# The gate product of a selective scan, on GpSimd in place of VectorE

### Which function is being tuned?

```python
# x (8, 4096, 1024); D_INNER = 2048, N_STATE = 16
h = layernorm(x) * (1 + ca) + sa
u, res = split(layernorm(h) @ W_in + b_in)          # 2048 channels each
u = silu(conv4(u) + conv_b)
dt, Bm, Cm = split(u @ W_x)
delta = softplus(dt @ W_dt + b_dt)
# for each position t:
#   state = exp(delta_t * A) * state + (delta_t * u_t) * B_t      (2048 x 16 states)
#   y_t   = sum over the 16 states of state * C_t
y = y + u * D
y = y * silu(res)                                   # the gate
x = x + ga * (y @ W_out + b_out + h)
x = x + gb * quantized_ffn(layernorm(x) * (1 + cb) + sb)
```

### Which lines change?

The product of `r_yg` with the gate leaves VectorE's program, where it stood ahead of the injection at scan 4 of the next group, and is the last thing in GpSimd's turn 5, behind the product with C of scan 4, with the same waits and the same semaphore.

```diff
--- before.py
+++ after.py
@@ dve_program
-            if n == 4 and j >= 1:
-                dve.wait_ge(s_yv, j)
-                if j <= G:
-                    dve.wait_ge(s_gr[(j - 1) % 2], 16 * ((j - 1) // 2 + 1))
-                t = LENGTH[(j - 1) // G]
-                dve.tensor_tensor(r_yg[(j - 1) % 2][:, 0:t], r_yg[(j - 1) % 2][:, 0:t],
-                                  r_g[(j - 1) % 2][:, 3 * t:4 * t], OP.mult).then_inc(s_yg, 1)
@@ pool_program, behind the product with C
+            j, n = divmod(u, NS)
+            if n == 5 and j >= 1:
+                pool.wait_ge(s_yv, j)
+                if j <= G:
+                    pool.wait_ge(s_gr[(j - 1) % 2], 16 * ((j - 1) // 2 + 1))
+                t = LENGTH[(j - 1) // G]
+                pool.tensor_tensor(r_yg[(j - 1) % 2][:, 0:t], r_yg[(j - 1) % 2][:, 0:t],
+                                   r_g[(j - 1) % 2][:, 3 * t:4 * t], OP.mult).then_inc(s_yg, 1)
```

### What did one profiled run look like?

One profiled execution on the slowest core, in us unless ns is written; L12 is line 12 of the kernel. 1 busy time (PEld: TensorE's weight loads), 2 busy tenths in 40 slices (PEclk: granted clock), 3 DMA queues, 4 the chain that ended last, 5 costly groups with the idle time before them and its releaser, 6 DMA issues.

```text
span 4131.0 us, 54145 instructions; the slowest of 8 cores (4104.9 to 4131.0 us)
## 1 busy us (share of the span) xinstructions
PE 2802.0 (68%) x11536; PEld 1072.2 (26%) x11536; DVE 3510.1 (85%) x3351; ACT 2606.0 (63%) x3459; POOL 2660.3 (64%) x2383
## 2 busy tenths in 40 slices
PE   2556748357466347467688786957569687796969
PEld 1212213022022113122233232313124233342424
DVE  3259988698998899899999999999999999999930
ACT  2467776776867576766684756655757484766733
POOL 1047675576766776776787887776778787665610
PEclk7767869578587569678789897979779888897989
DMA  9443456544444835633445354733335436354545
GB/s 168 141 115 123 154 151 177 161 134 149 154 149 149 181 110 169 185 109 112 150 128 186 101 163 122 224 107 118 123 117 160 156 113 199 113 147 148 154 139 158
DMA packets 254303, 600.47 MB, mean 145 GB/s; under 512 B 24832, under 2 KB 127840, under 8 KB 245792
## 3 DMA queue, kind: packets, MB, share of 16 engines
q1 hardware_dynamic: 243280, 571.12, 44.6%
q0 software_dynamic: 10704, 25.90, 4.2%
HBM read 490.43 MB, written 140.77 MB: 153 GB/s over the span
## 4 chain that ended last, share of the span: by engine, by line
PE 30%; issue 25%; DVE 19%; ACT 14%; DMA 6%; POOL 2%; SPq 2%; DVEq 1%; ACTq 0%; POOLq 0%
DVE b_h L1255 11%; PE ps_w L1485 9%; ACT ps_dA L937 5%; DVE r_bt L1222 4%; PE ps_w L1459 4%; PE ps_w L1499 4%; PE ps_y L1528 3%; PE ps_w L1414 3%; PE ps_w L1408 2%; POOL r_tmp L1603 2%; DMA r_w<-wout_bf 2%; ACT b_u L846 1%; ACT b_s L850 1%; DMA b_u<-xs 1%; ACT r_yg L953 1%
## 5 line engine op out<-in xcount | busy, mean ns | idle before, releaser
L1603 POOL TENSOR_TENSOR r_tmp<-b_h,b_C 128x1024 bf16<-128x1024 f32 (+1 forms) x1280 | 2224.0, 1737 | 854.9 <-DVE r_bt L1222 783.7
L1255 DVE TENSOR_TENSOR_SCAN b_h<-ps_dA,st_h,r_bt 128x1024 f32<-128x1024 f32 (+1 forms) x1280 | 2451.5, 1915 | 176.7 <-ACT ps_dA L937 142.5
L937 ACT ACTIVATE ps_dA<-r_g,c_A 128x1024 f32<-128x1024 bf16 (+1 forms) x1280 | 1205.8, 943 | 707.6 <-DVE b_h L1255 701.0
L1528 PE MATMUL ps_y<-r_tmp,c_eye 128*128 128x512 bf16 x2048 | 789.9, 455 | 751.5 <-POOL r_tmp L1603 610.3
L1222 DVE TENSOR_TENSOR r_bt<-r_g,b_B 128x1024 bf16<-128x1024 bf16 (+1 forms) x1280 | 753.0, 588 | 4.6 <-DMA r_g<-g_hbm 4.4
L1599 POOL COPY st_h<-b_h 128x1 f32<-128x1 f32 x1024 | 397.0, 388 | 415.0 <-DVE b_h L1255 331.1
L1485 PE MATMUL ps_w<-b_t,r_w 128*128 128x512 bf16 x2048 | 487.3, 388 | 20.7 <-ACT b_t L889 16.9
L1528 PEld LDWEIGHTS ps_y<-r_tmp,c_eye 128*128 128x128 bf16 x2048 | 182.6, 102 | 1206.6 <-issue 1099.6
L1499 PE MATMUL ps_w<-b_u,r_w 128*128 128x512 bf16 x2048 | 476.9, 382 | 0.0
L1408 PE MATMUL ps_w<-b_u,r_w 128*128 128x512 bf16 x896 | 233.7, 408 | 82.3 <-DVE b_s L1123 77.7
L1485 PEld LDWEIGHTS ps_w<-b_t,r_w 128*128 128x128 bf16 x2048 | 203.4, 100 | 275.7 <-issue 49.0
(11 more groups left out here) (175 smaller groups left out, 2638.6 us busy)
## 6 DMA issues: line engine op xcount, KB each, us to landing
r_w<-win_bf SPq DMA_DIRECT2D x112, 640.0 KB, 5.0
r_w<-w1q_bf SPq DMA_DIRECT2D x128, 512.0 KB, 4.0
r_w<-w2q_bf SPq DMA_DIRECT2D x128, 512.0 KB, 4.1
r_g<-g_hbm SPq DMA_DIRECT2D x48, 1024.0 KB, 6.0
g_hbm<-b_u SPq DMA_DIRECT2D x128, 256.0 KB, 2.7
r_w<-wout_bf SPq DMA_DIRECT2D x64, 512.0 KB, 4.3
b_u<-xs SPq DMA_DIRECT2D x32, 512.0 KB, 8.6
g_hbm<-b_u SPq DMA_DIRECT2D x32, 512.0 KB, 3.5
```

What stands on the lines that cost most here:

```text
L937: act.activation(ps_dA[u % 2][:, 0:t], r_g[j % 2][:, 0:t], AF.Exp, scale=c_A[:, g * NS + n:g * NS + n + 1]).then_inc(s_dA, 1)
L1255: dve.tensor_tensor_scan(r_h[u % 3][:, 0:t], ps_dA[u % 2][:, 0:t], r_bt[u % 3][:, 0:t], st_h[:, col:col + 1], op0=OP.mult, op1=OP.add).the ...
L1528: mm = pe.matmul(ps_y[:, hh * 512:(hh + 1) * 512], c_eye[:], r_tmp[v % 4][:, hh * 512:(hh + 1) * 512], start=(n == 0), stop=False)
L1603: pool.tensor_tensor(r_tmp[v % 4][:, 0:t], r_h[v % 3][:, 0:t], b_C16[:, o:o + t], OP.mult).then_inc(s_tmp, 1)
```

### How long did it take before?

| | |
|---|---|
| time, median of 3 | 4129.19 us (4123.83 to 4237.35) |
| the profiled execution, its own time | 4132.53 us |
| its span, slowest core | 4131.0 us (cores 4104.9 to 4131.0) |
| VectorE busy | 3510.1 us, 85% |
| GpSimd busy | 2660.3 us, 64% |
| ScalarE busy | 2606.0 us, 63% |
| TensorE matmul busy | 2802.0 us, 68% |
| VectorE waiting for ScalarE's exponential before a scan | 142.5 us, 106 times |
| GpSimd waiting for VectorE's injection before a product with C | 783.7 us, 689 times |
| the queue of SyncE waiting for the gate product before a load of `r_g` | 319.2 us, 29 times |

### What was predicted before the run?

VectorE was taken to bound the scan, most of the kernel. Stalls of 116 us less 45 saved gave +71 us, a third taken back left about +48: 4177 us, 1.2% slower, range 4125 to 4225.

### What happened to the run time?

The kernel now needs 1.9% more time.

| | before | after |
|---|---|---|
| ratio of the times, 95% interval | 1 | 1.0188 (1.0151 to 1.0226) |
| the profiled execution, its own time | 4132.53 us | 4202.16 us |
| its span, slowest core | 4131.0 us | 4200.4 us |
| VectorE busy | 3510.1 us, 85% | 3552.8 us, 85% |
| GpSimd busy | 2660.3 us, 64% | 2814.9 us, 67% |

The last row is a mean of the eight cores. The kernel became 1.9% slower: 0.0188 x 4127, the median of the kernel before over six executions, is 78 us.

What follows compares the result with a forecast made beforehand.

Steps and rivals of the forecast that it cites:

- VectorE bounds the scan, so its product is worth 45 us: In VectorE's queue, 700 to 3500 us: removing the gate product from 48 long and 32 short groups saves 45 us.
- An injection that meets a running product of GpSimd waits for its end: On VectorE at scan end: one injection per group, and the scan behind it, comes about 2.1 us later (short: 1.1).
- The forecast's other branch: If the injection wins the race, GpSimd falls a step behind and its next product blocks the next injection.
- GpSimd's gate product takes as long as its product with C: On GpSimd: the new product was estimated at 2.13 us for 1024 columns and 1.16 for 512.
- Added by stalls, 116 us; less the 45 saved that is 71, of which a third is taken back: Injection delays over 48 long and 32 short groups; net +71 us as upper case, about +48 after slack and catching up.
- Nothing else moves: Not stated in the prediction; its sum has terms only for VectorE's saving, injection delays and slack taken back.
- The way to the other side, 4084 us, with every stall avoided: GpSimd's product fits its idle time and delays no injection, so all 45 us are saved; no separate chance given.

### Why was the prediction right in its direction and range, and what it left out?

**The main cause of the outcome, a loss of 78 us, is the wait in SyncE's queue, about 53 us of it; the stalled injections (products of `r_g` and B on VectorE that wait for a product of GpSimd), net of what VectorE saved, are the other 24.** SyncE issues its transfers in the order of its program, and its load of `r_g` waits for the gate product. On GpSimd, behind the fifth product with C, the gate product ended 11.31 us after ScalarE's copy in the median, 3.53 before the change. The weight loads behind that wait left later: TensorE waited 60.6 us for the out projection's weights, 40.2 before, VectorE waited 232.7 us for TensorE, 209.6 before, and VectorE's idle time grew by 27 us. With only SyncE's load of `r_g` placed two turns later and its store of `r_yg` one, the changed kernel went from 1.0188 to 1.0058 of the time before, its stalls as they were, and the two waits fell to 35.0 and 207.1 us. The intervals of the two ratios leave 35 to 71 us for the queue. The remainder, 0.58%, is 24 us, 16 to 33 by its interval.

How much the queue costs depends on what stands beside it. With the gate product cut to 8 columns, which takes the stalls away, its late place on GpSimd cost 33 us against the same 8 columns on VectorE. And the parts don't add up: that run on GpSimd was 13 us slower than the kernel before (0.32%), one with the stalls alone 37 us (0.89%), 50 together and not 78. The full product gives its signal later still than one of 8 columns (a median of 11.31 against 9.51 us behind ScalarE's copy), and the stalls come on top; how the rest divides between the two is open.

The forecast was a loss of 48 us, to 4177 us, in a range of 4125 to 4225. The changed kernel took 4202 to 4219 us. By its steps:

- *VectorE bounds the scan, so its product is worth 45 us.* The product's spans, 46.3 us, were read rightly. Its worth was not: with it cut to 8 columns on VectorE, which took 34 us of spans away, the kernel gained 20 us (0.49%); at that rate the whole product is worth 27, an estimate. Not each microsecond of an engine that is busy for 85% of the span counts.
- *An injection that meets a running product of GpSimd waits for its end.* Right. One injection of 512 columns in the profile before told it, with 1.43 us beside a product of GpSimd where the next took 0.46; after, injections of over 1 us rose from 7 to 58 on core 0, with a mean of 1.98 us. The forecast's other branch, in which the injection wins and the next one is held instead, is about as frequent: 26 of the 58, against 22 that met the gate product.
- *GpSimd's gate product takes as long as its product with C.* Right: 2.13 us where it ran free, with bf16 inputs as with an fp32 one.
- *Added by stalls, 116 us; less the 45 saved that is 71, of which a third is taken back.* The mechanism was right and the size was off: the spans of the injections and the others grew by 81 us, not 116. With such stalls alone, 72 us of them by an extra product of constants on GpSimd, the kernel lost 37 us (0.89%), as over half of the stalled time came out of VectorE's idle time, which fell by 39 us. Net of the saving that is 10 to 17 us, or the 24 of the run with SyncE's load and store moved, where the forecast had 48.
- *Nothing else moves,* which the forecast assumed without saying it. This is the step that failed. The sum had no term for who waits for the product. The profile before had the row that called for one: SyncE's queue waited 319.2 us, 29 times, for exactly this product before a load. That the measured time lies in the forecast's range is in part luck: a missing loss of 53 us was partly met by a net price of the stalls that was twice too high, 48 us for 24.
- *The way to the other side, 4084 us, with every stall avoided.* Cutting the product to 8 columns on GpSimd comes near to that case (injections of 753.7 us in all, 751.9 before), and it ran 0.32% slower than before: the late place alone was enough to eat the gain.

The Trainium skill, SBUF — State Buffer, in its section "SBUF: two separate sides", says that VectorE and GpSimd share a pair of SBUF ports, that of a VectorE instruction with two SBUF inputs and a GpSimd instruction that reads SBUF the one that starts first has the pair for its whole length, and that the other is blocked. The changed kernel agrees: an injection that started 0.06 us ahead of the gate product kept 0.67 us, and one that started 0.11 us behind a product with C took 2.56. The kernel before has exceptions to the order, told in the last section: there an injection lost to a product that started 0.18 us behind it.

### What carries over to other kernels?

Before an instruction moves to another engine, list the waits on its semaphore, not just its length: a wait in an in-order DMA queue holds every transfer behind it, and it has to move along with the product. An engine with idle time is no free place if that idle time can't be used: here GpSimd was idle for 1471 us, over a third of the span, but for 783.7 us of it its next product was held back until VectorE's injection was done, and a product that reads SBUF in that time keeps the injection out. And take the worth of a removed instruction from a run that cuts it, where one can be had: here 34 us of busy time taken away brought 20.

### What did the runs show of the hardware that wasn't expected?

- An injection, which reads two SBUF tiles, took 2.56 us when it started 0.11 us behind a product of GpSimd, and 0.67 us when it started 0.27 us behind a memset of GpSimd that lasted 0.95 us. The product reads SBUF and the memset only writes it.
- In the trace of the kernel before, one injection took 4.61 us (start 1412.88). A product of GpSimd ended at 1414.15, and the injection went on waiting while GpSimd issued a DMA, made its one-column copy and ran the next product, 1414.80 to 1416.93. The waiting instruction didn't get its turn at the first end. Another injection there (start 1372.73, 2.88 us) started while GpSimd was issuing a DMA and no product ran, and still waited beyond the end of a product that started at 1372.91 and ended at 1375.04. What decides that was not tried.
- A product of 8 columns had a mean span of 0.42 us on GpSimd (the shortest 0.20) and of 0.15 us on VectorE; at 1024 columns it is 2.13, where nothing holds it, against 0.67.
